# First attention of an encoder kernel: two heads at a time in TensorE's row and column halves, probabilities divided before they are turned, results kept by feature

**Trace summary.** One profiled execution on the slowest core, in us unless ns is written; L12 is line 12 of the kernel. 1 busy time (PEld: TensorE's weight loads), 2 busy tenths in 40 slices (PEclk: granted clock), 3 DMA queues, 4 the chain that ended last, 5 costly groups with the idle time before them and its releaser, 6 DMA issues.

```text
span 4141.0 us, 59656 instructions
## 1 busy us (share of the span) xinstructions
PE 3319.3 (80%) x19936; PEld 2316.9 (56%) x19936; DVE 2264.0 (55%) x6019; ACT 1524.0 (37%) x3742; POOL 292.6 (7%) x480
## 2 busy tenths in 40 slices
PE   4699999955797796999788888383566469899699
PEld 4477777754594693443476586382346434444344
DVE  1466666514855755575855754344642355566545
ACT  2333333433563562355554554121111112255322
POOL 2100000011000000000000000302002200011000
PEclk7899999977999898899999999596668779889699
DMA  4200000023000000000000000263005415100044
GB/s 152 64 2 2 4 2 2 0 89 120 2 10 19 2 9 16 1 1 1 29 6 5 19 6 5 91 194 88 24 34 179 112 42 120 46 1 1 4 99 107
DMA packets 106081, 177.01 MB, mean 43 GB/s; under 512 B 30592, under 2 KB 76672, under 8 KB 101248
## 3 DMA queue, kind: packets, MB, share of 16 engines
q1 hardware_dynamic: 97376, 156.77, 13.4%
q0 software_dynamic: 7424, 16.86, 1.3%
q10 hardware_dynamic: 1056, 0.52, 0.0%
HBM read 149.12 MB, written 20.53 MB: 41 GB/s over the span
## 4 chain that ended last, share of the span: by engine, by line
PE 68%; DVE 15%; DMA 4%; POOL 4%; issue 3%; ACT 3%; DVEq 2%; SPq 0%; ACTq 0%; POOLq 0%
PE ps L1793 6%; PE ps L731 5%; PE ps L757 5%; PE ps L1141 5%; PE ps L2363 3%; PE ps L1155 3%; PE ps L1536 3%; PE ps L1169 3%; PE ps L1804 3%; PE ps L746 3%; PE ps L2399 2%; PE ps L2450 2%; POOL slots_in L340 2%; POOL arena L346 2%; PE ps L2395 2%
## 5 line engine op out<-in xcount | busy, mean ns | idle before, releaser
L1155 PE MATMUL ps<-arena 32*128 32x512 f32 (+3 forms) x1024 | 326.8, 577 | 10.5 <-ACT arena L1273 10.2
L1141 PE MATMUL ps<-arena 32*128 32x512 f32 (+3 forms) x1024 | 327.1, 594 | 10.1 <-DVE arena L1324 5.0
L757 PEld LDWEIGHTS ps<-arena 128*128 128x128 f32 x2048 | 262.1, 191 | 97.3 <-issue 96.1
L1273 ACT ACTIVATE arena<-ps 128x512 f32<-128x512 f32 (+3 forms) x384 | 199.2, 549 | 270.8 <-DVE ps L1360 136.7
L849 ACT ACTIVATE arena<-ps,arena 128x512 f32<-128x512 f32 x256 | 176.0, 688 | 315.0 <-DVE arena L925 313.7
L2524 ACT ACTIVATE arena<-arena 128x192 f32<-128x192 f32 x512 | 226.4, 443 | 134.9 <-DVE arena L2657 134.9
L1793 PE MATMUL ps<-xT,arena 128*128 128x512 f32 x544 | 260.1, 602 | 1.4 <-ACT arena L240 1.4
L731 PE MATMUL ps<-arena 128*128 (+1 forms) x512 | 259.4, 593 | 0.0
L757 PE MATMUL ps<-arena 128*128 (+1 forms) x2048 | 254.1, 269 | 0.1
L937 DVE COPY arena<-ps 128x512 f32<-128x512 f32 x256 | 176.7, 690 | 93.6 <-PE ps L746 91.0
L2339 PE MATMUL ps<-ident,arena 128*128 128x128 f32 x1024 | 146.2, 302 | 88.7 <-DVE arena L2643 87.5
(11 more groups left out here) (310 smaller groups left out, 6850.6 us busy)
## 6 DMA issues: line engine op xcount, KB each, us to landing
arena<-in_l_w SPq DMA_DIRECT2D x80, 512.0 KB, 4.5
arena<-gates_dram SPq DMA_DIRECT2D x64, 512.0 KB, 6.5
arena<-in_l_w SPq DMA_DIRECT2D x48, 514.0 KB, 4.6
arena<-slots_in SPq DMA_DIRECT2D x32, 256.0 KB, 3.0
arena<-in_l_w SPq DMA_DIRECT2D x34, 192.0 KB, 2.4
slots_out<-arena SPq DMA_DIRECT2D x20, 260.0 KB, 5.5
arena<-arena SPq DMA_DIRECT2D x68, 64.0 KB, 2.1
slots_in<-arena POOLq DMA_DIRECT2D x16, 256.0 KB, 9.9
```

Source lines behind the costliest of these rows:

```text
L757: o = pe.matmul(k.ps[:, 4 + s % 2, j * c.width:(j + 1) * c.width], b["pT"][:, step % 2, t * P:(t + 1) * P], b["v"].rearrange("p t d -> p ( ...
L1141: pe.matmul(k.ps[:, MAX_BANKS[mm % len(MAX_BANKS)], 0:cols], b["q"][group(j), g, bt * SEQ + t * P:bt * SEQ + (t + 1) * P], b["k"][group(j) ...
L1155: o = pe.matmul(k.ps[:, bank, first:SEQ], b["k"][group(j), g, bt * SEQ + t * P:bt * SEQ + (t + 1) * P], b["q2"][group(j), it % 2, first:SE ...
L1273: a.activation(to[:, first:SEQ], k.ps[:, bank, first:SEQ], ACT.Exp).then_inc(k.sem("fa_exp"), 1)
```

**Starting point.**

| | before |
|---|---|
| time, median of 3 runs | 4143.37 us (4143.2 to 4147.85) |
| the profiled execution: time, span | 4142.75 us, 4141.0 us |
| granted TensorE clock over the span | 0.877 of full speed |
| busy over the span: TensorE products | 3319.3 us (80%) |
| busy over the span: TensorE weight loads | 2316.9 us (56%) |
| busy over the span: VectorE, ScalarE, GpSimd | 2264.0, 1524.0, 292.6 us |
| first and last score product of the stage (line 731) | start at 173.9 and 794.9 us |
| out-projection tail: first and last transpose (line 790) | start at 803.5 and 845.8 us |

**Computes.**

```python
# X is the layer-normed input: 4 sequences of 512 tokens, 128 features. 16 heads of 64.
def _L0_attn_ref(X, Wq, Wk, Wv, Wpost):
    Q = (X @ Wq).reshape(n, s, NUM_HEADS, KEY_WIDTH)
    K = (X @ Wk).reshape(n, s, NUM_HEADS, KEY_WIDTH)
    V = (X @ Wv).reshape(n, s, NUM_HEADS, VALUE_WIDTH)
    raw_attn = jnp.einsum('bshe,bthe->bsth', Q, K * inv_sqrt_d)
    attn = jax.nn.softmax(raw_attn, axis=2)
    A = jnp.einsum('bsth,bthe->bshe', attn, V).reshape(n, s, NUM_HEADS * VALUE_WIDTH)
    A = jax.nn.gelu(A, approximate=False)
    return X + A @ Wpost
...
x = x + _L0_attn_ref(_layernorm(x, axis=-1), L0_attn_Wq, L0_attn_Wk, L0_attn_Wv, L0_attn_Wpost)
```

**Change tried.** The first attention gets functions of its own; the old ones (attention_layout to attention_dve above) are deleted with their masks.

- A step is now two heads of a pair: 128 steps. The two score products take 64 rows each, head 0 in rows 0 to 63 and head 1 in rows 64 to 127, and write two banks. The masked copies of Q are gone; the scale is applied when Q leaves PSUM.
- VectorE takes both heads' maxima in one instruction, and after the exponentials it divides both heads' probabilities by their sums, in place in SBUF.
- The probabilities are then turned. ScalarE copies head 0's turned block, VectorE head 1's.
- The value products have V (128 tokens x 64 features) as the stationary operand and 512 columns of turned probabilities moving; head 0 writes PSUM rows 0 to 63, head 1 rows 64 to 127. They run one unit (a pair and a sequence, four steps) behind, one key tile per step. The result stands by feature; ScalarE copies it out.
- The next pair's projections are made one chunk per step inside the loop, in one PSUM bank that ScalarE empties (V too, which VectorE copied before). All weights are loaded at the start.
- At the end GELU is applied in place by feature, and the output product follows with no transposes.

Removed lines are left out below, being those of the functions above.

```diff
+HEADS0, HD0 = 16, 64
 HEADS = 16
 KTILES = SEQ // P
+PAIRS0 = HEADS0 // 2
+STEPS0 = PAIRS0 * BATCH * KTILES
+CHUNKS0 = 3 * GROUPS
+TURN0, VALUE0, MADE0 = (4, 5), 6, 7
+LEAD_BANKS = (7, 6, 5, 4)
+ORDER0 = tuple((part, g) for g in range(GROUPS) for part in range(2)) + tuple((2, g) for g in range(GROUPS))
+def a0_step(s):
+    u, j = divmod(s, KTILES)
+    return u, j, u // BATCH, u % BATCH
+def a0_layout(k):
     a = k.arena
     a.reset()
     b = {}
+    b["w"] = a.take(PAIRS0, 3, P)
+    b["w_out"] = a.take(PAIRS0, P)
+    b["qk"] = b["q"], b["k"] = a.take(2, TOKENS), a.take(2, TOKENS)
+    b["v"] = a.take(2, TILES, P)
+    b["p"] = a.take(2, 2, SEQ)
+    b["pT"] = a.take(2, 2, KTILES, SEQ)
+    b["negmax"], b["sum"] = a.take(2, 2), a.take(2, 2)
+    b["att"] = a.take(PAIRS0, TOKENS)
     return b
...
+def a0_pe(k, pe, m, n, ln):
+    b = a0_layout(k)
+    transpose_pe(k, pe, k.xn, ln)
+    pe.wait_ge(k.sem("a0_first"), 16)
+    def make(pair, c):
+        part, g = ORDER0[c]
+        if pair == 0:
+            pe.wait_ge(k.sem("xT_ready"), k.xt_calls[m] * GROUPS + g + 1)
+            if c >= len(LEAD_BANKS):
+                pe.wait_ge(k.sem("a0_kept"), c - len(LEAD_BANKS) + 1)
+        else:
+            if pair == 1 and c == 0:
+                pe.wait_ge(k.sem("a0_rest"), 32)
+            pe.wait_ge(k.sem("a0_kept"), pair * CHUNKS0 + c)
+        bank = LEAD_BANKS[c % len(LEAD_BANKS)] if pair == 0 else MADE0
+        if part < 2:
+            o = pe.matmul(k.ps[:, bank, :], b["w"][:, pair, part, :], k.xT[:, g * GROUP:(g + 1) * GROUP], start=True, stop=True)
+        else:
             for j in range(TPG):
                 t = g * TPG + j
+                o = pe.matmul(k.ps[:, bank, j * P:(j + 1) * P], k.xT[:, t * P:(t + 1) * P], b["w"][:, pair, 2, :],
                               start=True, stop=True)
+        o.then_inc(k.sem("a0_made"), 1)
+    def scores(s):
+        u, j, pair, bt = a0_step(s)
+        if s >= 2:
+            pe.wait_ge(k.sem("a0_exps"), 2 * (s - 1))
+        else:
+            pe.wait_ge(k.sem("xT_ready"), (k.xt_calls[m] + 1) * GROUPS)
         if j == 0:
+            pe.wait_ge(k.sem("a0_kept"), pair * CHUNKS0 + 2 * bt + 2)
+        for h in range(2):
+            rows = slice(h * HD0, (h + 1) * HD0)
+            o = pe.matmul(k.ps[:, 2 * (s % 2) + h, :], b["q"][rows, pair % 2, (bt * KTILES + j) * P:(bt * KTILES + j + 1) * P],
+                          b["k"][rows, pair % 2, bt * SEQ:(bt + 1) * SEQ], start=True, stop=True)
+        o.then_inc(k.sem("a0_scored"), 1)
+    def turn(s):
+        for h in range(2):
+            pe.wait_ge(k.sem("a0_normed"), 2 * s + h + 1)
+            if s:
+                pe.wait_ge(k.sem(("a0_copied_act", "a0_copied_dve")[h]), s)
+            else:
+                pe.wait_ge(k.sem("a0_kept"), CHUNKS0)
+            for t in range(KTILES):
+                o = pe.transpose(k.ps[:, TURN0[h], t * P:(t + 1) * P], b["p"][:, s % 2, h, t * P:(t + 1) * P], k.ident[:, :])
+            o.then_inc(k.sem("a0_turned"), 1)
+    def values(u, t):
+        pair, bt = divmod(u, BATCH)
+        if t == 0:
+            pe.wait_ge(k.sem("a0_copied_act"), KTILES * (u + 1))
+            pe.wait_ge(k.sem("a0_copied_dve"), KTILES * (u + 1))
+            pe.wait_ge(k.sem("a0_kept"), pair * CHUNKS0 + 2 * GROUPS + bt + 1)
+            if u:
+                pe.wait_ge(k.sem("a0_evacuated"), u)
+        for h in range(2):
+            rows = slice(h * HD0, (h + 1) * HD0)
+            o = pe.matmul(k.ps[rows, VALUE0, :], b["v"][:, pair % 2, bt * KTILES + t, rows], b["pT"][:, u % 2, h, t, :],
+                          start=(t == 0), stop=(t == KTILES - 1))
+        if t == KTILES - 1:
+            o.then_inc(k.sem("a0_values"), 1)
+    for c in range(4):
+        make(0, c)
+        if c % 2:
+            scores(c // 2)
+    for c in range(4, CHUNKS0):
+        make(0, c)
+    for s in range(STEPS0):
+        u, j, pair, bt = a0_step(s)
+        if s + 2 < STEPS0:
+            scores(s + 2)
+        turn(s)
+        if u:
+            values(u - 1, j)
+        c = s % (BATCH * KTILES)
+        if pair + 1 < PAIRS0 and c < CHUNKS0:
+            make(pair + 1, c)
+    for j in range(KTILES):
+        values(STEPS0 // KTILES - 1, j)
+    for g in range(GROUPS):
+        pe.wait_ge(k.sem("a0_gelu"), g + 1)
+        for j in range(TPG):
+            t = g * TPG + j
+            for c in range(PAIRS0):
+                o = pe.matmul(k.ps[:, g, j * P:(j + 1) * P], b["att"][:, c, t * P:(t + 1) * P], b["w_out"][:, c, :],
+                              start=(c == 0), stop=(c == PAIRS0 - 1))
+        o.then_inc(k.sem("a0_out"), 1)
+def a0_act(k, a, m, n, ln):
+    b = a0_layout(k)
+    norm_act(k, a, ln)
+    transpose_act(k, a, k.xt_calls[m], k.xT)
+    def keep(pair, c):
+        part, g = ORDER0[c]
+        bank = LEAD_BANKS[c % len(LEAD_BANKS)] if pair == 0 else MADE0
+        a.wait_ge(k.sem("a0_made"), pair * CHUNKS0 + c + 1)
+        if pair > 1 and part == 2:
+            a.wait_ge(k.sem("a0_values"), (pair - 1) * BATCH)
+        if part < 2:
+            o = a.activation(b["qk"[part]][:, pair % 2, g * GROUP:(g + 1) * GROUP], k.ps[:, bank, :], ACT.Copy,
+                             scale=(1.0 / math.sqrt(HD0), 1.0)[part])
         else:
+            o = a.activation(b["v"][:, pair % 2, g * TPG:(g + 1) * TPG, :].rearrange("p t d -> p (t d)"), k.ps[:, bank, :], ACT.Copy)
+        o.then_inc(k.sem("a0_kept"), 1)
+    def exps(s):
+        a.wait_ge(k.sem("a0_maxima"), s + 1)
+        for h in range(2):
+            if s >= 2:
+                a.wait_ge(k.sem("a0_turned"), 2 * (s - 2) + h + 1)
+            a.activation(b["p"][:, s % 2, h, :], k.ps[:, 2 * (s % 2) + h, :], ACT.Exp, bias=b["negmax"][:, s % 2, h:h + 1],
+                         accum_out=b["sum"][:, s % 2, h:h + 1]).then_inc(k.sem("a0_exps"), 1)
+    def copy(s):
+        u, j, pair, bt = a0_step(s)
+        if u >= 2:
+            a.wait_ge(k.sem("a0_values"), u - 1)
+        a.wait_ge(k.sem("a0_turned"), 2 * s + 1)
+        a.activation(b["pT"][:, u % 2, 0, :, j * P:(j + 1) * P], k.ps[:, TURN0[0], :].rearrange("p (t q) -> p t q", t=KTILES),
+                     ACT.Copy).then_inc(k.sem("a0_copied_act"), 1)
+    def evacuate(u):
+        pair, bt = divmod(u, BATCH)
+        a.wait_ge(k.sem("a0_values"), u + 1)
+        a.activation(b["att"][:, pair, bt * SEQ:(bt + 1) * SEQ], k.ps[:, VALUE0, :], ACT.Copy).then_inc(k.sem("a0_evacuated"), 1)
+    for c in range(4):
+        keep(0, c)
+    exps(0)
+    for c in range(4, CHUNKS0):
+        keep(0, c)
+    for s in range(STEPS0):
+        u, j, pair, bt = a0_step(s)
+        if j == 0 and u >= 2:
+            evacuate(u - 2)
+        before, c = divmod(s - 1, BATCH * KTILES)
+        if s and before + 1 < PAIRS0 and c < CHUNKS0:
+            keep(before + 1, c)
+        if s + 1 < STEPS0:
+            exps(s + 1)
+        copy(s)
+    use_table(k, a, ACT.Gelu)
+    units = STEPS0 // KTILES
+    for u in (units - 2, units - 1):
+        evacuate(u)
+    for g in range(GROUPS):
+        for c in range(0, PAIRS0, 2):
+            part = b["att"][:, c:c + 2, g * GROUP:(g + 1) * GROUP]
+            a.wait_ge(k.sem("a0_evacuated"), units)
+            o = a.activation(part, part, ACT.Gelu)
+        o.then_inc(k.sem("a0_gelu"), 1)
+def a0_dve(k, v, m, n, ln):
+    b = a0_layout(k)
     norm_dve(k, v, ln, k.x[:, :, :], k.xn[:, :, :])
+    def maxima(s):
+        v.wait_ge(k.sem("a0_scored"), s + 1)
+        v.tensor_reduce(b["negmax"][:, s % 2, :], k.ps[:, 2 * (s % 2):2 * (s % 2) + 2, :], X_AXIS, ALU.max, negate=True)\
+            .then_inc(k.sem("a0_maxima"), 1)
+    def norm(s):
+        total = b["sum"][:, s % 2, :]
+        v.wait_ge(k.sem("a0_exps"), 2 * s + 2)
+        v.reciprocal(total, total)
         v.drain()
+        for h in range(2):
+            p = b["p"][:, s % 2, h, :]
+            v.tensor_scalar(p, p, total[:, h:h + 1], None, ALU.mult).then_inc(k.sem("a0_normed"), 1)
+    def copy(s):
+        u, j, pair, bt = a0_step(s)
+        if u >= 2:
+            v.wait_ge(k.sem("a0_values"), u - 1)
+        v.wait_ge(k.sem("a0_turned"), 2 * s + 2)
+        v.tensor_copy(b["pT"][:, u % 2, 1, :, j * P:(j + 1) * P], k.ps[:, TURN0[1], :].rearrange("p (t q) -> p t q", t=KTILES))\
+            .then_inc(k.sem("a0_copied_dve"), 1)
+    maxima(0)
+    maxima(1)
+    for s in range(STEPS0):
+        norm(s)
+        if s + 2 < STEPS0:
+            maxima(s + 2)
+        copy(s)
+    v.tensor_tensor(k.x[:, :, :], k.x[:, :, :], k.xn[:, :, :], ALU.add)
+    v.drain()
+    for g in range(GROUPS):
+        v.wait_ge(k.sem("a0_out"), g + 1)
+        xg = k.x[:, g * TPG:(g + 1) * TPG, :]
+        o = v.tensor_tensor(xg, k.ps[:, g, :].rearrange("p (a b) -> p a b", a=TPG), xg, ALU.add)
+    o.then_inc(k.sem("x_updated"), 1)
...
-attn0 = attention_kind(A0, 1)
+attn0 = {"norms": 1, "transposes": 1, "gates": 0, "backs": 0, "sync": a0_sync, "tensor": a0_pe, "scalar": a0_act, "vector": a0_dve}
```

(228 more changed lines are left out.)

70 lines of the change are left out of this document (2 added, 68 removed).

**Forecast.** TensorE was taken to bound the stage: 3.25 us a step, 3.6 with waiting, 461 us for 128 steps, plus 12 us of leading projections. With a shorter tail about 178 us were saved: 3965 us, range 3915 to 4045.

**After the run.** Run time went down by 3.8%.

| | before | after |
|---|---|---|
| time, median of four runs each | 4145.61 us (4143.2 to 4149.07) | 3989.62 us (3984.15 to 3992.29) |
| ratio after / before | | 0.9622, 95% interval 0.9609 to 0.9635 |
| the profiled execution: time, span | 4142.75, 4141.0 us | 3984.15, 3982.4 us |
| the attention stage: first transpose of its normed input to the end of its last addition | 158.7 to 850.4: 691.6 us | 160.1 to 698.8: 538.7 us |
| all other stages (span less stage) | 3449.4 us | 3443.7 us |

The kernel is 156 us faster. The stage gave 153 us. The other stages, which the change does not touch, are 6 us shorter in the second trace; no run here shows why.

A forecast was written before the change was run, and what follows sets the result against it.

The forecast's parts named there:

- a margin added for another reason: Loop step: 0.35 us a step added because three nearly level engines wait on each other in a fixed order.
- TensorE bounds the stage, before and after: First attention's loop: TensorE sets the time, busy 627.9 of 629 us before the change at full clock.
- Disjoint halves overlap; 0.88 us for each pair of products: Score products (disjoint rows) and value products (disjoint columns) of a step run at the same time, 0.88 us a pair.
- The row that the prediction took its 0.12 us from: A later attention's four column groups: 46.17 us for 384 instructions, 0.12 us each against 0.44 alone.
- TensorE needs 3.25 us a step, waiting makes it 3.6: New step: scores 0.88, turning 0.85, values 0.88, projections 0.65 make 3.25 us; engines waiting on each other make it 3.6.
- The other engines: New step: VectorE about 3.2 us, with a 1,024-wide maximum of at most 1.37; ScalarE about 3.0 us.
- Lead and tail: Around the loop: 12 us of leading projections; the tail, without transposes and copies, falls from 48 to about 36 us.
- The strongest way to the other side: no overlap, about 4150 us: Score and value products do not overlap: TensorE about 5.0 us a step, loop 640 us; chance of slower 0.05.

**Why the prediction was right, and which of its terms were off.**

**The outcome and its cause.** The kernel went from 4145.6 to 3989.6 us, ratio 0.9622. The main cause is that products in disjoint halves of TensorE run at the same time, in a stage that TensorE bounds. With both score products put into the same 64 rows the kernel took 4101.9 us, and with both value products in the same 64 columns 4089.2 us: 112 and 100 us above the changed kernel. Either overlap undone costs about two thirds of the whole gain of 156 us, so by their sum, 212 us, the kernel would not have gained without both. What kept the gain from being larger are the borders between phases that tile the array differently, about 81 us by the account below.

**Time and range.** Forecast were 3965 us, range 3915 to 4045, and a saving of 178 us; 156 us were saved. Direction and main mechanism, the overlap, held; one cost was missing from the sum, and that the time came so close is in part luck, since a margin added for another reason covered half of it.

**"TensorE bounds the stage, before and after."** Held. It was busy 627.9 of 629 us in the loop before and 472.4 of 472.4 after, at the full granted clock both times. Afterwards the chain that ended last has only TensorE in it over steady steps.

**"Disjoint halves overlap; 0.88 us for each pair of products."** The prediction had read the overlap from another attention's products in four column groups, 0.12 us an instruction against 0.44 alone, and it held. Its size was right for the products and wrong for the phases. Where value products stand behind one another, as at the end of the loop, a pair takes 0.86 us: 16 instructions start every 0.43 us two by two. Inside a step the score phase takes 1.06 us and the value phase 1.01. The Trainium skill, in "TensorEngine Tiling (Array Packing)", section Available Configurations, lists two tiles of the array where each uses 64 rows, and two where each uses 64 columns. The trace agrees: with both products put into one half the score phase took 1.91 us against 1.06 and the value phase 1.86 against 1.01, each longer by one product, 0.85 us.

**The missing term: changing the tiling.** A step of two heads is a phase of scores (row halves), one of turning the probabilities (whole array), one of values (column halves) and, in 84 of the 128 steps, a projection chunk (whole array). The prediction summed their products and had no price for going from one tiling to the next. The steps show it: 4.15 us with a projection, where four phases of 0.86 us (two instruction intervals of 0.43 us) make 3.44, and 3.09 us without, where three make 2.58. That is 0.17 to 0.18 us a border, four or three a step. The Trainium skill, in "TensorEngine Tiling (Array Packing)", section Key Properties, says that a change of tiling mode drains TensorE. The trace agrees as far as it shows this: the first weight load of each phase comes only with the end of the phase before, while between phases on the whole array it comes up to 0.43 us ahead of its product. Two runs tell a border cost from a cost of every phase. Scores on all 128 rows have the same serial products as scores in one half, but some 210 borders fewer over the loop, and took 4063.2 us against 4101.9 (stage 611.3 against 648.5 us). With the projection moved beside the turning, both on the whole array, the step fell from 4.15 to 3.95 us, the stage from 538.7 to 522.5, the kernel to 3975.3 us. Over the loop, 84 steps with four borders and 44 with three would make 468; about ten are missing, as the first four steps have no values and the last two no scores. The loop took 479.5 us, of which 462 phases of 0.86 us are 397 and waits 1: the other 81 us are 0.18 us for each of some 458 borders.

The row that the prediction took its 0.12 us from already held a border. These are the four-group products in the trace of the kernel before, and the first product behind them:

```profile
1724.05 1.92 PE L1169 MATMUL ps<-arena 128*32 128x512 f32 x16
...
1725.90 0.69 PE L1141 MATMUL ps<-arena 32*128 32x512 f32 x1
```

Sixteen instructions, four at a time at 0.43 us, are 1.72 us; the next phase, tiled by rows, starts 1.85 us after them, 0.13 us later. Spread over sixteen instructions the difference did not show. That it is a border is read from this trace and was not tested by a run.

**"TensorE needs 3.25 us a step, waiting makes it 3.6."** One term stood in for another. The products alone come to 397 / 128 = 3.10 us a step (a projection chunk was put at 0.65 us a step and is 84 x 0.86 / 128 = 0.56) and the borders to 81 / 128 = 0.63, with 0.01 of waiting 3.75 in all: the loop took 479.5 us for 128 steps. The 0.35 us added for three engines waiting on each other in a fixed order stood for nothing that happened: with VectorE's division left out, 118 us less work for it in the loop, steps stayed at 4.15 and 3.09 us and the stage at 538.7 us. The added term had the right sign, the wrong reason and little more than half of the 0.63 us that the borders cost. The steps took 479.5 us against 461 forecast. That is 18.5 of the 25 us by which the stage's saving, 153 us, fell short of 178; the lead and the tail below are the rest.

**The other engines.** VectorE was put at 3.2 us a step and ScalarE at 3.0. Measured over 472.4 us, or about 125 steps, they are busy for 347 and 304 us: 2.8 and 2.4. The maximum of 1,024 columns took 1.225 us, not two times 0.687.

**Lead and tail.** The leading projections took 13.9 us (163.7 to 177.6) against 12 forecast. The tail was to shrink from 48 to 36 us. From the end of the last step to the last addition it went from 48.4 to 41.7 us, 5 us less of a saving than forecast: the transposes and copies are gone, but the last unit's value products (3.65 us) now fall into it, and TensorE stands still from 662.2 to 666.8 us, until ScalarE has moved the last results and applied GELU to the first group.

**"The strongest way to the other side: no overlap, about 4150 us."** Neither half of it came. The two runs that undo one overlap each add 110 and 104 us to the stage; added up, 214 us would have made the change a loss of some 58 us, a sum of two runs and not a run of its own. The time named for that case, from 5.0 us a step, was too low for the same reason as the forecast: it had no borders in it.

**What to carry to other kernels.**

Where TensorE bounds a stage, put small products of independent heads into disjoint row or column halves: here a pair of 512-column float32 products took the 0.86 us of one. Then count the changes of tiling in a step as well as the products, and order the phases so that those with the same tiling stand side by side: here swapping two lines took 16 us off a stage of 539. Before adding a margin for engines waiting on each other, look at whether TensorE's phases add up to its span. In this kernel a phase longer than the 0.43 us of each pair of instructions, with weights that were not loaded ahead, was a border and not a wait.
